# Roll layer by two images with VectorE's queue reordered and the exponentials summed on ScalarE, and attention's output bias added in the embedding

## Chip, cores and metric

The kernel runs on one core of one Trainium2 chip. The metric is the device time of one execution in microseconds. Before the change three executions took 1069.63, 1071.5 and 1072.02 us; the median is 1071.5.

## What is computed

Thirty-two images of 36 patches and 32 text tokens each give 32 x 68 = 2176 tokens of 256 features, fp32 throughout. Two layers follow, each an attention and a mixture of experts; this is the reference cut to what matters here:

```
h = patches(x) @ tok_W.T + tok_b ; h = concat(h, txt)            # embedding, 68 tokens an image
h = h + window_attention(layernorm(h)) @ Wo + bo                 # 16 heads, softmax
h = h + mixture_0(layernorm(h))                                  # 8 of 64 experts a token, and a shared one
x = layernorm(h)
z = softmax_over_tokens((x @ W_A.T) * 16 ** -0.5)                # 16 heads, one weight a token and head
v = x @ W_V.T
out[i] = sum over j <= i of z[(i - j)] * v[j]                    # "roll": a causal convolution over 68 tokens
h = h + out @ W_O.T + b_O
h = h + mixture_1(layernorm(h))                                  # 1 of 8 experts a token
```

## The kernel before

Tokens lie in 17 tiles of 128 rows. The residual h, the normalised xn and its transpose xT stay in SBUF. The program is a row of stages, each a block with one hand-written queue per engine; engines meet at the end of a block, and inside it they meet through semaphores only. Each engine executes its queue in order, so the order in which the calls are written is the order of the work.

**Embedding** (`embed_and_norm`). Four batches of 8 images (4, 4, 4 and 5 tiles). TensorE sums the patches, ScalarE moves the sums (L239), TensorE turns them into rows (L295), VectorE copies them to h (L326), measures (L329, L332) and normalises (L338), TensorE turns the result back (L305), ScalarE moves it to xT (L252). SyncE loads patches, text, constants and then attention's weights wq, wk, wv and biases, bo last (L220 to L224).

**Window attention** (`window_attention`). Units of one image and half of the heads, 64 in all, eight to a block. For each: scores on TensorE (L521), mask and maximum on VectorE (L566, L570), the subtraction on GpSimd (L425), the exponential on ScalarE (L618), turn and weighting on TensorE (L489, L504), reciprocal and normalisation on VectorE (L549, L553). In the first block VectorE adds bo to two tiles of h after each unit (`add_bias`, L545), and to the last tile at the end. The sum with the projection into h comes in the next stage.

**Roll layer** (`roll_layer`). Sixteen groups of two images, with a software pipeline over steps i: group g1 = i - 1 is normalised and projected to z and v, g2 = i - 2 is convolved through a discrete Fourier transform, the output tile of g3 = i - 3 is normalised for the last mixture, and VectorE combines the eight gathered expert rows of the tile that g = i will need. In one step:

- TensorE: forward transform of v of g2 in two parts, real and imaginary (L1610, called *forwards* here); turn of the incoming tile (L1583); z (*mix logits*, L1591); v (*values*, L1601); turn of the outgoing tile; inverse transform of g2 (*inversion*, L1635); turn of z of g1 (*turned mix*, L1616); projection of g2 (L1645, L1647); router logits of the outgoing tile (*choice*, L1668); forward transform of z (*forward mix*, L1622). For the groups 0, 1 and 15 matmuls without a use stand between these as fillers.
- VectorE: scale of the incoming tile (L1869); sum of the projection (L1889); measure of the outgoing tile (L1861, L1862); four *multiplications* of v's and z's transforms (L1901); scale of the outgoing tile; maximum of z and its subtraction (L1874, L1875); four combines (L1854); sum, reciprocal and multiply of z (L1880 to L1882); four more combines; measure of the incoming tile.
- ScalarE: root, normalisation (L1772) and move (L1778) of the incoming tile; root and normalisation of the outgoing one; move of z (L1751) and v (L1758) out of PSUM; move of the outgoing tile (L1783); exponential (L1787); moves of the inversion (L1744), of the turned z (L1791) and of its transform (L1798).
- GpSimd: the gathers of the expert rows, up to four tiles ahead. SyncE: stores of the outgoing rows.

The layer norm's root is computed as an exponential of a logarithm, so that ScalarE needs no change of tables within the layer.

## Time and profile before

| what | value |
|---|---|
| median of three executions | 1071.5 us |
| the profiled execution's own time | 1072.1 us |
| its span, first to last instruction | 1070.3 us |
| mean granted TensorE clock | 0.938 |
| TensorE, VectorE, ScalarE, GpSimd busy | 928.9, 591.7, 420.7, 523.0 us |
| embedding | 0 to 50.8 us |
| window attention | 50.8 to 232.5 us |
| first mixture | 232.5 to 634.7 us |
| roll layer, start with the shared expert | 634.7 to 678.3 us |
| roll layer, fifteen intervals between groups | 678.3 to 855.2 us |
| roll layer, end | 855.2 to 871.5 us |
| second mixture | 871.5 to 1070.3 us |

The stages run one after another, so what a stage loses or gains moves all that follows. The shares of busy time are means over stages with different limits; what sets the time of a stage is read from the queues within it. "Granted clock" is TensorE's: 1.00 is 2.4 GHz, 0.50 is 1.2 GHz, and values between are means over a window. An execution's own time is 1.8 us longer than the span: that part lies before the first and after the last instruction.

### The profile page before, as it was taken

To read this page: it belongs to the slowest core of one execution; us is meant where nothing else is said; L and a number is where in the kernel's file an instruction comes from. 1 tells how busy PE (TensorE), PEld (TensorE's weight loads), DVE (VectorE), ACT (ScalarE), POOL (GpSimd) and SP (SyncE) were. 2 spreads that over 40 slices of the span, in tenths; PEclk is the share of its full clock that TensorE was granted. 3 is DMA by queue.
4 is the path that set the end of the run, shared out by engine and by line. 5 is a ranking of instruction groups with operands and counts; after the bars stand their busy time and mean duration, and the time that the engine had idled before them with its cause. 6 is when DMAs were issued, how large, how long until landed. Compare 5 with 4: busy or idle time off the path is not lost. (4 is left out here: it accounts for less than half of the span.)

```text
span 1070.3 us, 29582 instructions
## 1 busy us (share of the span) xinstructions
PE 928.9 (87%) x10270; PEld 740.1 (69%) x10270; DVE 591.7 (55%) x1502; ACT 420.7 (39%) x1158; POOL 523.0 (49%) x714
## 2 busy tenths in 40 slices
PE   8689999987824999999999987889888945999996
PEld 6557777766823888888888876455555535888895
DVE  1678888866896677533333425687877551111111
ACT  2346676742424343343434421243433312332331
POOL 0055655620502777777677717777773002333332
PEclk9889999979968999999999999898998986999998
DMA  7010000002002988977788833354482046476650
GB/s 254 14 32 2 0 0 0 1 2 76 10 0 83 321 261 263 295 230 221 251 267 254 236 93 96 104 130 123 123 289 71 21 172 223 141 262 216 262 155 25
DMA packets 79820, 149.27 MB, mean 139 GB/s; under 512 B 18892, under 2 KB 53327, under 8 KB 75760
## 3 DMA queue, kind: packets, MB, share of 16 engines
q1 hardware_dynamic: 34768, 77.15, 21.4%
q0 software_dynamic: 17712, 47.88, 16.0%
q10 hardware_dynamic: 27248, 23.09, 6.4%
q8 instruction: 49, 0.80, 0.3%
q14 instruction: 43, 0.35, 0.1%
HBM read 200.22 MB, written 31.73 MB: 217 GB/s over the span
## 5 line engine op out<-in xcount | busy, mean ns | idle before, releaser
L1309 POOL DMA_INDIRECT x_x<-m_x_rows,x_idx x170 | 165.8, 975 | 74.6 <-issue 35.5
L1335 PE MATMUL x_pup<-x_xt,x_w 128*128 128x128 f32 (+1 forms) x2176 | 183.9, 251 | 0.0
L1335 PEld LDWEIGHTS x_pup<-x_xt,x_w 128*128 128x128 f32 (+1 forms) x2176 | 167.9, 165 | 5.8 <-issue 5.7
L1571 POOL DMA_INDIRECT rl_y<-m_y_rows,rl_idx x136 | 133.7, 983 | 45.6 <-issue 36.9
L1405 DVE TENSOR_TENSOR x_hid<-x_gate,x_pup 128x128 f32<-128x128 f32 x170 | 49.0, 288 | 148.0 <-ACT x_gate L1377 141.3
L1349 PE MATMUL x_pdown<-x_w,x_hid 128*128 128x256 f32 (+1 forms) x408 | 104.2, 389 | 0.2 <-DVE x_y L1412 0.2
L1373 ACT ACTIVATE x_xt<-x_pturn 128x256 f32<-128x256 f32 x170 | 65.2, 383 | 89.0 <-PE x_pturn L1320 86.1
L425 POOL TENSOR_TENSOR wa_probs<-wa_probs,wa_peak 68x544 f32<-68x544 f32 x64 | 70.8, 1106 | 59.5 <-DVE wa_peak L570 59.5
L2295 DVE TENSOR_TENSOR x_y<-x_pdown,x_b 128x256 f32<-128x256 f32 x21 | 8.9, 425 | 153.4 <-PE x_pdown L2251 153.4
L2281 ACT ACTIVATE x_hid<-x_pup,x_b 128x128 f32<-128x128 f32 (+1 forms) x200 | 52.7, 355 | 96.0 <-PE x_pup L2234 95.8
L1377 ACT ACTIVATE x_gate<-x_pup 128x128 f32<-128x128 f32 x170 | 47.1, 277 | 92.8 <-PE x_pup L1335 92.1
L1320 PE MATMUL x_pturn<-cst,x_x 128*128 128x128 f32 x340 | 68.0, 282 | 9.6 <-DMA x_x<-m_x_rows,x_idx 9.6
L1412 DVE COPY x_y<-x_pdown 128x256 f32<-128x256 f32 x170 | 71.3, 420 | 2.0 <-PE x_pdown L1349 0.5
L1320 PEld LDWEIGHTS x_pturn<-cst,x_x 128*128 128x128 f32 x340 | 45.3, 142 | 37.1 <-issue 13.1
L1854 DVE SCALAR_TENSOR_TENSOR h<-rl_y,m_wt,h 128x256 f32<-128x256 f32 x136 | 65.8, 484 | 3.8
L2190 POOL DMA_INDIRECT out_h<-x_y,m_ids_out x21 | 21.2, 1007 | 93.5 <-DVE x_y L2298 87.3
L618 ACT ACTIVATE wa_probs<-wa_probs 68x544 f32<-68x544 f32 x64 | 42.1, 658 | 51.7 <-POOL wa_probs L425 51.6
L1294 POOL COPY x_idx<-m_ids 128x1 uint32 (+1 forms) x170 | 37.2, 219 | 41.5 <-POOLq L902 40.5
L2234 PE MATMUL x_pup<-x_xt,late_w 128*128 128x128 f32 x384 | 48.2, 287 | 3.7 <-ACT x_xt L2271 1.9
L2234 PEld LDWEIGHTS x_pup<-x_xt,late_w 128*128 128x128 f32 x384 | 47.1, 202 | 6.2 <-issue 3.7
L1349 PEld LDWEIGHTS x_pdown<-x_w,x_hid 128*128 128x128 f32 (+1 forms) x408 | 48.1, 173 | 3.9 <-DVE x_hid L1405 0.6
L566 DVE TENSOR_TENSOR wa_probs<-wa_scores,cst 68x544 f32<-68x544 f32 x64 | 46.0, 718 | 8.1 <-PE wa_scores L521 5.8
(327 smaller groups left out, 1895.0 us busy)
## 6 DMA issues: line engine op xcount, KB each, us to landing
x_w<-in_experts SPq DMA_DIRECT2D x204, 384.0 KB
late_w<-in_w SPq DMA_DIRECT2D x28, 1024.0 KB, 12.3
m_y_rows<-x_y ACTq DMA_DIRECT2D x170, 128.0 KB
xT<-in_w SPq DMA_DIRECT2D x12, 1024.0 KB, 6.2
xn<-in_w SPq DMA_DIRECT2D x10, 1024.0 KB, 10.5
h<-in_w SPq DMA_DIRECT2D x10, 1024.0 KB, 14.6
m_x_rows<-xn SPq DMA_DIRECT2D x34, 128.0 KB, 1.8
x_x<-m_x_rows,x_idx POOLq DMA_INDIRECT x170, 4.7
```

The source lines that it names most:

```text
L425: nc.gpsimd.tensor_tensor(probs[:, slot4, :, :], probs[:, slot4, :, :], peak[:, slot2, :].unsqueeze(2).broadcast_to([S, HC, S]), ALU.subtr ...
L1309: nc.gpsimd.indirect_dma_start(x[:, s, :], None, x_rows, bass.IndirectOffsetOnAxis(ap=idx[:, s:s + 1], axis=0))\
L1320: mm = nc.tensor.transpose(pturn[:, bank, c * P:(c + 1) * P], x[:, s, c * P:(c + 1) * P], ident)
L1335: mm = nc.tensor.matmul(pup[rows:rows + wide, bank, m * P + side * wide:m * P + (side + 1) * wide], w[:, lane, first:first + wide], xt[:, ...
L1349: mm = nc.tensor.matmul(pdown[rows, s % 2, 0:D], hid[:, s, rows], w[:, lane, UP:W], start=True, stop=True)
L1373: nc.scalar.activation(xt[:, s, :], pturn[:, bank, 0:D], ACT.Copy).then_inc(turn_moved, 1)
L1405: nc.vector.tensor_tensor(hid[:, s, :], gate[:, s, :], pup[:, bank, P:2 * P], ALU.mult)\
L1412: nc.vector.tensor_copy(y[:, s, :], pdown[:, s % 2, 0:D]).then_inc(down_moved, 1)
L1571: nc.gpsimd.indirect_dma_start(y[:, t % YR, kk, :], None, y_rows, bass.IndirectOffsetOnAxis(ap=idx[:, n:n + 1], axis=0))\
L1854: nc.vector.scalar_tensor_tensor(h[:, t, :], y[:, t % YR, kk, :], wt[:, t, kk:kk + 1], h[:, t, :], ALU.mult, ALU.add).then_inc(added, 1)
L2234: mm = nc.tensor.matmul(pup[rows:rows + wide, s, half, to:to + wide], w1[l][:, c, first:first + wide], xt[:, s, at:at + wide], start=(c == ...
L2281: ins = nc.scalar.activation(hid[:, s, f, side * wide:(side + 1) * wide], pup[:, s, f // HB, at:at + wide], ACT.Gelu, bias=b1[:, l, f:f + 1])
```

## The change

It does four things.

1. The bias bo is loaded ahead of the attention weights, with a semaphore of its own, and VectorE adds it to h in the embedding: the tiles of a batch after the next batch is normalised, those of the last two batches after the last normalisation. It leaves `window_attention`.
2. In the roll layer ScalarE moves z out negated, VectorE finds the least in place of the greatest, and ScalarE computes exp(-z + least) in two instructions, one for each image, which also write the sums. VectorE's subtraction and sum go.
3. VectorE's step is reordered: two of the four multiplications come first, ahead of the scale; the other two behind it; the outgoing measure is followed by four combines; scale, least, two combines, reciprocal and multiply of z, two combines.
4. TensorE's and ScalarE's steps are reordered. TensorE issues the first forward behind the forward mix of the same group, the inversion ahead of the outgoing turn, and the choice last. ScalarE moves z and v earlier and the outgoing tile later.

VectorE in the middle of the roll layer, before (one step):

```order
L1874 TENSOR_REDUCE rl_zpeak<-rl_z 16x2
L1875 TENSOR_TENSOR rl_z<-rl_z,rl_zpeak 16x136
L1854 SCALAR_TENSOR_TENSOR h<-rl_y,m_wt,h 128x256 x4
L1880 TENSOR_REDUCE rl_zsum<-rl_z 16x2
L1881 RECIPROCAL rl_zsum<-rl_zsum 16x2
L1882 TENSOR_TENSOR rl_z<-rl_z,rl_zsum 16x136
L1854 SCALAR_TENSOR_TENSOR h<-rl_y,m_wt,h 128x256 x4
L1861 BN_STATS rl_stats<-h 128x6
L1862 BN_AGGR rl_mv<-rl_stats 128x2
L1869 SCALAR_TENSOR_TENSOR rl_shift<-rl_mv,rl_rstd 128x1
L1889 TENSOR_TENSOR h<-h,rl_pr 128x256
L1861 BN_STATS rl_stats<-h 128x6
```

and now, from the least of z on:

```order
L1883 TENSOR_REDUCE rl_zleast<-rl_z 16x2
L1861 SCALAR_TENSOR_TENSOR h<-rl_y,m_wt,h 128x256 x2
L1887 RECIPROCAL rl_zsum<-rl_zsum 16x2
L1888 TENSOR_TENSOR rl_z<-rl_z,rl_zsum 16x136
L1861 SCALAR_TENSOR_TENSOR h<-rl_y,m_wt,h 128x256 x2
L1868 BN_STATS rl_stats<-h 128x6
L1869 BN_AGGR rl_mv<-rl_stats 128x2
L1907 TENSOR_TENSOR rl_term<-rl_pf,rl_zf 68x512 x2
L1876 SCALAR_TENSOR_TENSOR rl_shift<-rl_mv,rl_rstd 128x1
L1907 TENSOR_TENSOR rl_term<-rl_pf,rl_zf 68x512 x2
L1895 TENSOR_TENSOR h<-h,rl_pr 128x256
L1868 BN_STATS rl_stats<-h 128x6
```

The subtraction and the sum are gone, the combines stand as 4, 2 and 2, and the multiplications as two pairs around the scale of the incoming tile.

TensorE from the turned mix of one group on, before:

```order
L1616 MATMUL rl_pz<-cst,rl_z 68x16 x2
L1645 MATMUL rl_pr<-late_b_o,cst 128x256
L1647 MATMUL rl_pr<-late_w_o,xT 128x256 x2
L1668 MATMUL rl_po<-late_wr,rl_x 128x8 x2
L1622 MATMUL rl_pz<-rl_zt,cst 68x32 x2
L1610 MATMUL rl_pf<-rl_v,cst 68x512 x2
L1583 MATMUL rl_pt<-cst,xn 128x128 x2
L1591 MATMUL rl_pz<-xT,late_w_a 16x136 x2
L1601 MATMUL rl_pv<-late_w_v,xT 68x256 x4
L1583 MATMUL rl_pt<-cst,xn 128x128 x2
L1635 MATMUL rl_po<-cst,rl_term 64x68 x32
```

and now:

```order
L1618 MATMUL rl_pz<-cst,rl_z 68x16 x2
L1647 MATMUL rl_pr<-late_b_o,cst 128x256
L1649 MATMUL rl_pr<-late_w_o,xT 128x256 x2
L1624 MATMUL rl_pz<-rl_zt,cst 68x32 x2
L1612 MATMUL rl_pf<-rl_v,cst 68x512
L1670 MATMUL rl_po<-late_wr,rl_x 128x8 x2
L1612 MATMUL rl_pf<-rl_v,cst 68x512
L1585 MATMUL rl_pt<-cst,xn 128x128 x2
L1593 MATMUL rl_pz<-xT,late_w_a 16x136 x2
L1603 MATMUL rl_pv<-late_w_v,xT 68x256 x4
L1637 MATMUL rl_po<-cst,rl_term 64x68 x32
L1585 MATMUL rl_pt<-cst,xn 128x128 x2
```

The choice (`rl_x`) has moved from the projection's end to behind the first forward, the forwards have come apart, and the outgoing turn stands behind the inversion.

VectorE at the end of the embedding, before:

```order
L332 BN_AGGR n_mv<-n_stats 128x2 x2
L334 RECIPROCAL n_rstd<-n_std 128x5
L338 TENSOR_SCALAR xn<-h,n_mv,n_rstd 128x256 x5
L207 UNCONDITIONAL_BRANCH
L542 UNCONDITIONAL_BRANCH
L578 MEMSET wa_vals 68x2304
L579 MEMSET wa_ones 68x48
```

and now:

```order
L338 BN_AGGR n_mv<-n_stats 128x2 x2
L340 RECIPROCAL n_rstd<-n_std 128x5
L344 TENSOR_SCALAR xn<-h,n_mv,n_rstd 128x256 x5
L325 TENSOR_TENSOR h<-h,late_b 128x256 x9
L207 UNCONDITIONAL_BRANCH
L551 UNCONDITIONAL_BRANCH
L581 MEMSET wa_vals 68x2304
L582 MEMSET wa_ones 68x48
```

Nine adds of the bias (`late_b`) stand between the last normalisation and the branch that ends the block.

The diff, without the lists of semaphores, the renamed tiles and the three waits for attention's weights that count 96 in place of 112:

```diff
@@ -217,11 +217,11 @@
                     if i == 1:
                         sp.dma_start(txt[:, :, :], a["txt"]).then_inc(txt_in, 16)
                         sp.dma_start(cst[:, :], a["consts"]).then_inc(consts_in, 16)
+                sp.dma_start(attn["bo"][:, :], a["bo"].broadcast_to([P, D])).then_inc(bo_in, 16)
                 for name in ("wq", "wk", "wv"):
                     sp.dma_start(attn[name][:, :, :], a[name]).then_inc(attn_in, 16)
                 for name in ("bq", "bk", "bv"):
                     sp.dma_start(attn[name][:, :], a[name]).then_inc(attn_in, 16)
-                sp.dma_start(attn["bo"][:, :], a["bo"].broadcast_to([P, D])).then_inc(attn_in, 16)
...
             def _(dve):
+                def add_bias(i):
+                    dve.wait_ge(bo_in, 16)
+                    dve.wait_ge(normed, BATCHES[i][1])
+                    for t in range(*BATCHES[i]):
+                        nc.vector.tensor_tensor(h[:, t, :], h[:, t, :], attn["bo"][:, :], ALU.add).then_inc(residual_biased, 1)
+
                 for i in range(NB):
                     lo, hi = BATCHES[i]
                     for n in range(lo, hi + 2):
@@ -337,6 +343,9 @@
                     for t in range(lo, hi):
                         nc.vector.tensor_scalar(xn[:, t, :], h[:, t, :], mv[:, t, 0:1], rstd[:, t:t + 1],
                                                 ALU.subtract, ALU.mult).then_inc(normed, 1)
+                    if i:
+                        add_bias(i - 1)
+                add_bias(NB - 1)
...
             def _(dve):
-                def add_bias(t):
-                    nc.vector.tensor_tensor(h[:, t, :], h[:, t, :], bo[:, :], ALU.add).then_inc(biased, 1)
-
...
@@ -571,16 +577,12 @@
                             .then_inc(peaked, 1)
                         if not (start and step < 3):
                             normalise(unit - 3, (step - 3) % 2, start and step < 5)
-                        if start:
-                            for t in range(2 * step, 2 * step + 2):
-                                add_bias(t)
...
                 blocks(dve, body)
-                add_bias(NT - 1)
                 for step in range(3):
...
                     outs = tiles_out(g3)
                     if has2:
-                        forward(g2, 0)
                         forward(g2, 1)
                     if g1 in FILLED:
                         fill_logits(g1, 4)
@@ -1715,25 +1716,26 @@
                         values(g1)
                     if has2 and not has1:
                         fill_values(g2, 4)
+                    if has2:
                         invert(g2)
+                    if has2 and not has1:
                         fill_values(g2, 3)
                         project(g2)
                     for t in outs:
                         turn("out", t)
                     if g1 in FILLED:
                         fill_values(g1, 4)
-                    if has2 and has1:
-                        invert(g2)
                     if has1:
                         turn_mix(g1)
                     if has2 and has1:
                         project(g2)
-                    for t in outs:
-                        choose(t)
                     if g1 in FILLED:
                         fill_values(g1, 2)
                     if has1:
                         forward_mix(g1)
+                        forward(g1, 0)
+                    for t in outs:
+                        choose(t)
                     if i == NG + 1:
                         fill_values(NG - 1, 10)
...
                     nc.scalar.activation(z[:, :, :].rearrange("m b s -> m (b s)"), pz[0:H, 0:GC], ACT.Copy,
-                                         scale=float(HD) ** -0.5).then_inc(z_moved, 1)
+                                         scale=-float(HD) ** -0.5).then_inc(z_moved, 1)
...
                 def exp(g):
-                    act.wait_ge(z_shifted, g + 1)
-                    nc.scalar.activation(z[:, :, :], z[:, :, :], ACT.Exp).then_inc(exped, 1)
+                    act.wait_ge(least_found, g + 1)
+                    for b in range(GI):
+                        ins = nc.scalar.activation(z[:, b, :], z[:, b, :], ACT.Exp, bias=zleast[:, b:b + 1], scale=-1.0,
+                                                   accum_out=zsum[:, b:b + 1])
+                    ins.then_inc(exped, 1)
...
                         move_turned("in", t)
+                    if has1:
+                        move_mix(g1)
                     if has2 and not has1:
                         move_out(g2)
                     if outs:
                         root("out", outs)
+                    if has1:
+                        move_values(g1)
+                    if outs:
                         normalise("out", outs)
-                    if has1:
-                        move_mix(g1)
-                        move_values(g1)
-                    for t in outs:
-                        move_turned("out", t)
                     if has1:
                         exp(g1)
                     if has2 and has1:
                         move_out(g2)
+                    for t in outs:
+                        move_turned("out", t)
                     if has1:
                         move_mix_turned(g1)
                         move_mix_forwarded(g1)
...
-                def mix_shift(g):
+                def mix_least(g):
                     dve.wait_ge(z_moved, g + 1)
-                    link(nc.vector.tensor_reduce(zpeak[:, :], z[:, :, :], AX.X, ALU.max))
-                    nc.vector.tensor_tensor(z[:, :, :], z[:, :, :], zpeak[:, :].unsqueeze(2).broadcast_to([H, GI, S]),
-                                            ALU.subtract).then_inc(z_shifted, 1)
+                    if g:
+                        dve.wait_ge(z_normed, g)
+                    nc.vector.tensor_reduce(zleast[:, :], z[:, :, :], AX.X, ALU.min).then_inc(least_found, 1)
 
                 def mix_norm(g):
                     dve.wait_ge(exped, g + 1)
-                    link(nc.vector.tensor_reduce(zsum[:, :], z[:, :, :], AX.X, ALU.add))
                     link(nc.vector.reciprocal(zsum[:, :], zsum[:, :]))
                     nc.vector.tensor_tensor(z[:, :, :], z[:, :, :], zsum[:, :].unsqueeze(2).broadcast_to([H, GI, S]),
...
-                def multiply(g):
+                def multiply(g, part):
                     s = g % 2
                     dve.wait_ge(zf_moved, g + 1)
                     if g >= 2:
                         dve.wait_ge(inverted, g - 1)
-                    for i, part, zpart in ((0, 0, 0), (2, 0, 1), (1, 1, 1), (3, 1, 0)):
+                    for i, zpart in (((0, 0), (2, 1)) if part == 0 else ((1, 1), (3, 0))):
...
                     outs, now = tiles_out(g3), tiles_in(i)
+                    if has2:
+                        multiply(g2, 0)
                     if has1:
                         scale("in", tiles_in(g1))
-                    if has2 and not has1:
-                        multiply(g2)
+                    if has2:
+                        multiply(g2, 1)
                     if outs:
                         add_projected(g3)
                         dve.wait_ge(proj_added, g3 + 1)
                     for t in outs:
                         measure("out", t)
-                    if has2 and has1:
-                        multiply(g2)
-                    if outs:
-                        scale("out", outs)
                     if i == 0:
                         shared(0, 7)
                         combine(0, 0, K0)
                         measure("in", 0)
                         shared(7, LATE + 2)
                         dve.wait_ge(sh_added, LATE)
-                    if has1:
-                        mix_shift(g1)
                     if now:
                         combine(now[-1], 0, K0 // 2)
+                    if outs:
+                        scale("out", outs)
+                    if has1:
+                        mix_least(g1)
+                    if now:
+                        combine(now[-1], K0 // 2, K0 - 2)
                     if has1:
                         mix_norm(g1)
                     if now:
-                        combine(now[-1], K0 // 2, K0)
+                        combine(now[-1], K0 - 2, K0)
                         measure("in", now[-1])
```

## Rows read from the trace of the kernel before

**Rows 1.** Windows of the roll layer's steps: us, busy of the five engines, PEclk, DMA share, GB/s
```profile
736.60:749.70 13.10, 12.30 (x101) 7.25 (x101) 9.47 (x24) 4.32 (x15) 9.99 (x11) 0.73 0.43 127
...
760.50:771.50 11.00, 9.45 (x101) 6.17 (x100) 9.13 (x24) 4.42 (x14) 8.56 (x9) 1.00 0.48 132
...
782.50:795.20 12.70, 11.16 (x101) 7.47 (x100) 9.34 (x25) 4.42 (x15) 9.65 (x11) 0.87 1.01 398
```

**Rows 2.** Timeline of VectorE in one step: start, us, engine, line, op, names
```profile
761.30 0.16 DVE L1869 SCALAR_TENSOR_TENSOR rl_shift<-rl_mv,rl_rstd 128x1 f32<-128x1 f32 x1 [0.60 <-ACT rl_rstd L1766]
...
765.78 0.28 DVE L1874 TENSOR_REDUCE rl_zpeak<-rl_z 16x2 f32<-16x136 f32 x1 [0.83 <-ACT rl_z L1751]
766.10 0.29 DVE L1875 TENSOR_TENSOR rl_z<-rl_z,rl_zpeak 16x136 f32<-16x136 f32 x1
...
768.29 0.28 DVE L1880 TENSOR_REDUCE rl_zsum<-rl_z 16x2 f32<-16x136 f32 x1
...
768.79 0.29 DVE L1882 TENSOR_TENSOR rl_z<-rl_z,rl_zsum 16x136 f32<-16x136 f32 x1
```

**Rows 3.** Timeline of TensorE in the same step
```profile
758.12 0.24 PE L1616 MATMUL rl_pz<-cst,rl_z 16*68 16x16 f32 x2 [0.96 <-DVE rl_z L1882]
...
759.69 0.51 PE L1668 MATMUL rl_po<-late_wr,rl_x 128*128 128x8 f32 x4
760.05 0.41 PE L1622 MATMUL rl_pz<-rl_zt,cst 68*68 68x32 f32 x4
760.30 1.91 PE L1610 MATMUL rl_pf<-rl_v,cst 68*68 68x512 f32 x4
762.15 0.44 PE L1583 MATMUL rl_pt<-cst,xn 128*128 128x128 f32 x2
763.06 0.64 PE L1591 MATMUL rl_pz<-xT,late_w_a 128*16 128x136 f32 x4 [0.47 <-ACT xT L1778]
763.62 1.94 PE L1601 MATMUL rl_pv<-late_w_v,xT 128*68 128x256 f32 x8
...
766.01 2.12 PE L1635 MATMUL rl_po<-cst,rl_term 68*64 68x68 f32 x64
769.13 0.24 PE L1616 MATMUL rl_pz<-cst,rl_z 16*68 16x16 f32 x2 [1.00 <-DVE rl_z L1882]
```

**Rows 4.** Timeline of ScalarE in the same step
```profile
761.49 0.60 ACT L1772 ACTIVATE xn<-h,rl_shift,rl_rstd 128x256 f32<-128x256 f32 x1 [0.23 <-DVE rl_shift L1869]
...
765.66 0.59 ACT L1758 ACTIVATE rl_v<-rl_pv 68x512 f32<-68x512 f32 x1
...
766.42 0.32 ACT L1787 ACTIVATE rl_z<-rl_z 16x136 f32<-16x136 f32 x1
```

**Rows 5.** Timeline of the layer's last forward and the multiplications behind it
```profile
854.98 1.91 PE L1610 MATMUL rl_pf<-rl_v,cst 68*68 68x512 f32 x4
...
856.17 2.48 DVE L1901 TENSOR_TENSOR rl_term<-rl_pf,rl_zf 68x512 f32<-68x512 f32 x4 [5.95 <-PE rl_pf L1610]
```

**Rows 6.** Windows of attention, eight units each, columns as in rows 1
```profile
57.83:82.80 24.97, 21.09 (x332) 14.63 (x336) 22.39 (x43) 13.64 (x28) 14.95 (x17) 0.94 0.01 2
82.80:102.87 20.07, 19.45 (x408) 14.32 (x397) 17.57 (x33) 13.61 (x32) 12.26 (x17) 1.00 0.01 3
102.87:123.44 20.57, 20.38 (x417) 15.11 (x416) 17.77 (x32) 14.30 (x33) 12.25 (x18) 1.00 0.00 0
```

**Rows 7.** The add's line: count, ns at least, median, most; then the embedding's end; then two adds
```profile
L545 DVE TENSOR_TENSOR h<-h,late_b x17: 410/434/851, 59.2 to 224.8; 128x256 f32<-128x256 f32 x17
...
47.23 1.71 DVE L338 TENSOR_SCALAR xn<-h,n_mv,n_rstd 128x256 f32<-128x256 f32 x5
...
48.43 2.09 ACT L252 ACTIVATE xT<-emb_pn 128x256 f32<-128x256 f32 x5 [1.52 <-PE emb_pn L305]
...
50.79 0.64 POOL L419 COPY wa_xb<-xT 128x544 f32<-128x544 f32 x1 [35.95 <-POOLq L207]
...
59.22 0.75 DVE L545 TENSOR_TENSOR h<-h,late_b 128x256 f32<-128x256 f32 x2
```

22 lines of the change are left out of this document (11 added, 11 removed).

## Prediction, before the result was known

> **What bounds the kernel now.** I began with the page's busy shares, which say little here: the change touches three places only: the embedding, the window attention and the roll layer. So the question is which engine's queue is late last in each. I then cut the trace at the roll layer's steps (there are sixteen groups of two images, so fifteen intervals from one group to the next, 176.9 us in all). Eight intervals take 10.8 to 11.0 us at a granted clock of 1.00 of 2.4 GHz; five take 12.5, 13.1, 12.7, 12.6 and 13.0 us at 0.73 to 0.87 on average; the first and the last, 12.9 and 12.7 us at 1.00, carry the filling of the pipeline and the fillers [rows 1]. In the full-clock step VectorE is the one that sets the pace: it idles only twice, 0.60 us for ScalarE's root and 0.83 us for the moved z [rows 2]. TensorE's single long wait is the 1.00 us ahead of the turned mix, for VectorE's last z multiply; it also waits 0.47 us for xT [rows 3]. GpSimd's gathers are no bound: they run ahead and end over 20 us before the last combine, which is why VectorE never waits for them.
>
> In attention the first eight units of the softmax take 24.97 us and the next eight 20.07, later ones 20.57 [rows 6]. VectorE is busy for 22.39 of those first 24.97 us, which is where the bias adds stand. At the end of the embedding VectorE ends its last normalisation at 48.94 (47.23 + 1.71) and ScalarE its last move at 50.52 (48.43 + 2.09); GpSimd, which waits for no data there, begins attention at 50.79, so all engines pass the block's end together, 0.27 us after the last one [rows 7].
>
> **The bias adds.** Seventeen adds leave attention, sixteen of them from the first eight units. If units ran from the first at the later pace, the first sixteen would take 2 x 20.57 = 41.1 us and not 45.0 (24.97 + 20.07), 3.9 us less [rows 6]. I take 3.0, since the first four units also wait for the first scores, which no add causes. The bounds are 2 us (the units right after the adds already catch up, 20.07 against 20.57) and 3.9.
>
> Eight of the adds are hidden in the embedding: VectorE waits for TensorE between batches there, 3.2 us and 1.4 us, and four adds take four times 0.34 plus 0.07, about 1.4 us. Nine adds come after the last normalisation and are hidden by nothing but ScalarE's moves. An add took 410 ns at the least, 434 in the median and 851 at most [rows 7]; the second of a pair adds 0.34 us (0.75 - 0.41), so nine take 3.1 us, so VectorE ends at 48.94 + 3.1 = 52.1 instead of waiting from 48.94, and the block's end moves from 50.5 to 52.1: 1.6 us later. All engines wait for that. The same nine adds at the 851 ns of the longest would take 7.7 us and cost 6.1 us. Nothing runs on GpSimd then: it had been idle for 35.95 us when attention began [rows 7]. So I keep the short value, with 1.5 and 6.1 as the ends.
> The Trainium skill (SBUF — State Buffer, "Who interferes with whom") says that a VectorE instruction with two SBUF inputs contends with a GpSimd instruction that reads SBUF; by that rule the adds lose what they suffered in attention when they move to the embedding, and by the 851 ns without the rule the net would be a loss; the spread of 410 to 851 ns agrees with it.
>
> The bias's own load moves ahead of wq, wk and wv on SyncE's queue, by one DMA. Its consumer comes first at about 33 us, the weights' at 50.8; loads issued before 15 us landed within 12.4, so this costs nothing. Net of the two stages: -3.0 + 1.6 = -1.4 us.
>
> **The roll layer, VectorE's side.** Each step loses the subtraction (0.29) and the sum (0.27), with their hand-overs 0.6 us, out of 11.0 - 0.60 - 0.83 = 9.6 us of work [rows 2]: 9.0 us are left. The first half of the multiplications stands ahead of the scale, so that the 0.60 us are covered, and the second part of the combine is split. If VectorE alone counted, steps would be 9.0 us. It does not.
>
> **The roll layer, TensorE's side.** Call the start of the turned mix 0. In the kernel before it is followed by projection, choice, forward mix, and the first forward starts at 2.18 (760.30 - 758.12) [rows 3]. The choice, 0.36 us (760.05 - 759.69), moves behind it, so now it starts at 1.82. A forward's result reaches VectorE 1.19 us after its start (854.98 to 856.17) [rows 5], at 3.0. VectorE, after two combines and a measure, is ready at about 1.6, and sits idle for 1.4 us: its queue is in order, and behind the waiting multiplication stands the scale of the next normalisation, whose root is ready at about 2.8. Two multiplications are busy for 1.28 us [rows 5], and the next instruction starts just before they end, so I take 1.2 and the scale starts at 4.2. From there every link is in the trace: scale to normalise 0.19 (761.30 to 761.49) [rows 2, 4], normalise to turn 0.66, turn to mix logits 0.91, logits to values 0.56, values and one turn 2.39 (763.62 to 766.01), inversion 2.1, then the next turned mix [rows 3]. The sum is 4.2 + 0.19 + 0.66 + 0.91 + 0.56 + 2.39 + 2.1 = 11.0 us. That is the period of before. The wait of 1.0 us ahead of the turned mix goes, since VectorE has z ready in time, and what is late next is the scale: TensorE has issued its second forward by 3.9 (choice 0.36 and two forwards of 0.86 after 1.82) and waits until 5.05 for the normalised tile, 1.15 us where it waited for almost nothing.
>
> **The exponentials.** They become two of 16x68, each with an accumulated sum, which the trace does not show. The nearest row is one of 16x136 at 0.32 us [rows 4]; two cost between 0.4 (each a little over half) and 1.3 (each 0.32 and the same again to write the sum). ScalarE moves the values 2.04 us after their start (763.62 to 765.66), at 8.55, normalises the outgoing tile at 9.05 and reaches the exponentials at 9.55 [rows 3, 4]. I take 0.32 each, the whole of that row: z is summed at 10.2, the reciprocal follows (0.2 us) and the turned mix may start 0.34 us after its multiply (768.79 to 769.13) [rows 2, 3], at 10.75, before TensorE comes to it at 11.0. At 1.3 us it would be 11.4, 0.4 a step over fifteen steps, 6 us. Below 0.9 us it costs nothing; the negated scale and the reduce to the least cost what they did.
> So at full clock I put the roll layer at no change, -1 to +6 us with the exponentials' bounds.
>
> **The clock.** It fell to half (1.2 GHz) three times in the fifteen steps, once for a short stretch (12.7 us in place of 11.0) and twice for longer ones (12.5 and 13.1); with the shorter step after each, a fall cost 1.5 us or 3.4 us, 8.3 in all [rows 1]. Each fall came soon after the wait ahead of the turned mix, but most such waits brought none [rows 1, 3]. The change removes this wait and puts a longer one, 1.15 us and then 0.5, around the turn. I keep three falls, and price the other numbers as rivals.
>
> **Sum.** -3.0 + 1.6 + 0.0 = -1.4 against the profiled execution's own 1072.1, 1070.7; that execution is 0.6 above the median of the three runs, so 1070.1.
>
> **Rivals.**
> VectorE's side wins and the falls go. For it: the only wait beside which the clock fell disappears, and if the choice or the scale come earlier than in my walk, the next bound is the z chain at 10.75 down to 10.4 (9.0 of work and 1.4 of waiting). Against: nine links, all from rows, give 11.0. Without the falls 1070.1 - 8.3 = 1062; with 0.3 a step also, 1057.
> The other side, a lower clock: the new wait on TensorE, 1.15 us between the second forward and the turn, with 0.5 us after it, brings more falls. TensorE is now the bound, so none of a fall is absorbed by VectorE's slack; at 1.5 to 3.4 us each, two more falls of 2.8 turn the net into +4 (1076), four more into 1081. It decides from the second extra fall. For it: the waits in a row grow from 1.0 to 1.65 us. Against: the engine had been idle for 0.5 us at that place without a fall.
> The change does nothing but move adds: the attention gain is 2.0 and the tail 1.6 or more, the exponentials are dear (+0.1 to 0.4 a step): 1071.1 to 1077.
>
> **How the numbers follow.** The forecast has 0.42, the faster rival 0.26, the lower clock 0.24, the dear exponentials 0.08. What cannot be told from no change is 0.2% or 2.1 us, so 1069.4 to 1073.6. The forecast's own range is 1068 to 1073: of its 0.42 some 0.14 fall below 1069.4 and 0.02 above 1073.6. The faster rival gives nearly all of its 0.26, a total of 0.40; slower is 0.02 + 0.23 + 0.05 = 0.30; 0.30 remains. The range 1060 to 1081 takes in the missing falls and four more falls, but not 0.3 a step on top of the first or a fall in most steps.
>
> **What would show it.** In the profile after: full-clock intervals of 10.9 to 11.1 us; TensorE's wait ahead of the turned mix gone and one of about 1.1 us ahead of the incoming turn; VectorE idle 1.4 us ahead of its first multiplication, for TensorE's forward; two exponentials of 0.2 to 0.35 us; nine adds of 0.41 us behind the last normalisation and TensorE's first projection at 52.4; the ninth unit's mask 1 to 2 us earlier than 82.8. I am wrong if steps are under 10.7 us at full clock, if the adds are hidden or if the clock falls in none or in more than five of the fifteen steps.

## The result, and the profile after

| | before | after |
|---|---|---|
| median | 1071.5 us | 1087.12 us |
| executions | 1069.63, 1071.5, 1072.02 | 1080.59, 1087.12, 1087.44 (a further one 1092.93) |
| the profiled execution's own time | 1072.1 us | 1080.59 us |
| its mean granted clock | 0.938 | 0.919 |

The ratio is 1.0149, with a 95% interval of 1.0076 to 1.0222: the change made the kernel 1.5% slower in these executions. The forecast was 1070.1 us with a range to 1081. Twenty later executions of the same kernel (experiments 13 and 16 below) show that this is the upper of two levels: ten of them took 1064 to 1071 us and ten 1087 to 1096. A ratio leaves out executions that lie over 1.5% above the kernel's fastest; for a kernel with two levels it therefore speaks of the lower one, and the text gives the others beside it.

**The embedding and attention came out near the sum.** VectorE at the end of the embedding, the masks of the first and the ninth unit in attention, and then TensorE's first projection:

```profile
47.33 1.71 DVE L344 TENSOR_SCALAR xn<-h,n_mv,n_rstd 128x256 f32<-128x256 f32 x5
48.95 3.10 DVE L325 TENSOR_TENSOR h<-h,late_b 128x256 f32<-128x256 f32 x9
...
59.39 0.72 DVE L572 TENSOR_TENSOR wa_probs<-wa_scores,cst 68x544 f32<-68x544 f32 x1 [4.33 <-PE wa_scores L530]
...
80.13 0.72 DVE L572 TENSOR_TENSOR wa_probs<-wa_scores,cst 68x544 f32<-68x544 f32 x1 [0.18 <-POOL wa_probs L434]
```
```profile
52.38 2.15 PE L469 MATMUL wa_job<-xT,late_w 128*128 128x272 f32 x4 [2.18 <-PEq L207]
```

The nine adds take the 3.1 us of the forecast, the projection starts at 52.38 (forecast 52.4), and the first eight units take 20.74 us where they took 24.97 [rows 6]. The first mask is 1.56 us later than before, the ninth 2.67 earlier, and the last mask of attention, at 220.8, is 1.9 earlier: the forecast was 1.4.

**The roll layer at full clock** is also near the walk. TensorE in one step of the kernel after:

```profile
711.52 1.05 PE L1612 MATMUL rl_pf<-rl_v,cst 68*68 68x512 f32 x2
712.42 0.51 PE L1670 MATMUL rl_po<-late_wr,rl_x 128*128 128x8 f32 x4
712.78 1.06 PE L1612 MATMUL rl_pf<-rl_v,cst 68*68 68x512 f32 x2
714.76 0.44 PE L1585 MATMUL rl_pt<-cst,xn 128*128 128x128 f32 x2 [0.92 <-ACT xn L1774]
715.67 0.64 PE L1593 MATMUL rl_pz<-xT,late_w_a 128*16 128x136 f32 x4 [0.47 <-ACT xT L1780]
716.23 1.95 PE L1603 MATMUL rl_pv<-late_w_v,xT 128*68 128x256 f32 x8
718.11 2.13 PE L1637 MATMUL rl_po<-cst,rl_term 68*64 68x68 f32 x64
720.17 0.44 PE L1585 MATMUL rl_pt<-cst,xn 128*128 128x128 f32 x2
720.58 0.14 PEld L1618 LDWEIGHTS rl_pz<-cst,rl_z 16*68 16x68 f32 x2 [0.22 <-DVE rl_z L1888]
720.59 0.24 PE L1618 MATMUL rl_pz<-cst,rl_z 16*68 16x16 f32 x2
```

VectorE in the same step:

```profile
712.72 1.28 DVE L1907 TENSOR_TENSOR rl_term<-rl_pf,rl_zf 68x512 f32<-68x512 f32 x2 [1.44 <-PE rl_pf L1612]
713.92 0.14 DVE L1876 SCALAR_TENSOR_TENSOR rl_shift<-rl_mv,rl_rstd 128x1 f32<-128x1 f32 x1
...
720.06 0.15 DVE L1887 RECIPROCAL rl_zsum<-rl_zsum 16x2 f32<-16x2 f32 x1 [0.65 <-ACT rl_z L1790]
```

And the first image's exponential on ScalarE:

```profile
719.26 0.34 ACT L1790 ACTIVATE rl_z<-rl_z,rl_zleast 16x68 f32<-16x68 f32 x1
719.50 0.18 ACT L1790 ACTIVATION_READ_ACCUMULATOR rl_z<-rl_z,rl_zleast 16x1 f32 x1
```

VectorE sits 1.44 us ahead of its first multiplication (forecast 1.4), the scale behind it is late, and TensorE waits 0.92 us ahead of the incoming turn (forecast 1.15), then 0.47; the wait of [rows 3] ahead of the turned mix is gone, though its weight load (`PEld`) still waits 0.22 us for z: z and TensorE now arrive nearly together. The step is 10.85 us (forecast 11.0, before 11.00). The exponentials are dearer than I took: 0.34 and 0.18 for each image, and 0.77 us from the first start (719.26) to the last end (719.84 + 0.19) instead of 0.64.

**The loss is in the clock.** Windows of three steps of the kernel after: one at full clock, one with a short fall, one of the last seven before the last interval:

```profile
709.74:720.59 10.85, 9.46 (x102) 6.20 (x101) 8.41 (x23) 4.82 (x18) 8.22 (x9) 1.00 0.50 130
720.59:733.09 12.50, 11.11 (x101) 6.88 (x100) 8.44 (x23) 4.84 (x18) 9.45 (x11) 0.86 0.45 128
...
783.62:797.26 13.64, 12.24 (x102) 7.46 (x101) 8.42 (x23) 4.82 (x18) 10.29 (x12) 0.75 0.97 327
```

and, in the same columns, windows laid along the granted clock:

```profile
760.90:767.80 6.90, 5.86 (x24) 2.99 (x26) 5.00 (x13) 1.93 (x6) 5.38 (x6) 0.52 0.37 103
767.80:774.60 6.80, 6.32 (x82) 4.42 (x78) 3.53 (x10) 3.01 (x13) 5.28 (x6) 0.99 0.49 147
774.60:781.40 6.80, 5.89 (x24) 3.02 (x26) 4.85 (x13) 1.83 (x6) 5.09 (x6) 0.51 0.33 99
781.40:788.20 6.80, 6.35 (x82) 4.43 (x78) 3.50 (x10) 2.96 (x13) 5.16 (x6) 0.98 0.79 165
```

Three falls of 3.4 us (from 692.7, 726.8 and 750.7 us; each costs 1.6 us) are followed by seven of 6.8 us. From 760.9 to 849.7 the clock is in turn at 1.2 GHz for 6.8 us and at 2.4 for 6.8 us, and the steps take 13.62 to 13.66 us, just as long as both together. So each fall finds the same instructions as the one before. In such a step:

```profile
786.69 1.05 PE L1612 MATMUL rl_pf<-rl_v,cst 68*68 68x512 f32 x2
788.67 0.69 PE L1585 MATMUL rl_pt<-cst,xn 128*128 128x128 f32 x2 [0.92 <-ACT xn L1774]
789.83 1.09 PE L1593 MATMUL rl_pz<-xT,late_w_a 128*16 128x136 f32 x4 [0.47 <-ACT xT L1780]
790.85 3.68 PE L1603 MATMUL rl_pv<-late_w_v,xT 128*68 128x256 f32 x8
794.46 2.50 PE L1637 MATMUL rl_po<-cst,rl_term 68*64 68x68 f32 x64
```
```profile
796.41 0.15 DVE L1887 RECIPROCAL rl_zsum<-rl_zsum 16x2 f32<-16x2 f32 x1 [3.09 <-ACT rl_z L1790]
```

The fall begins at the wait ahead of the turn and slows logits (1.09 for 0.64), values (3.68 for 1.94) and a part of the inversion; VectorE waits 3.09 us for the exponentials, which come that much later. The fifteen intervals from the first turned mix (675.58) to the last (863.51) take 187.9 us, against 174.7 before (677.28 to 852.01). Without falls they would take 163.4, as experiment 12 shows. The falls cost 24.5 us: three of 1.6 and seven of 2.8. Before they cost 8.3. The execution of 1087.12 us, the median, has no trace; what its further 6.5 us are is not shown, and a row of long falls that begins earlier would give them (see experiment 16).

### The profile page after: what moved, and what is told of

Same layout as the page of the kernel before. It is cut to its first block and busy times, and to the rows that moved or that the text cites. A ratio compares the mean times of both kernels' runs of the same rounds, so it can differ in the third digit from the quotient of the medians.

```text
span 1078.8 us, 29649 instructions
## 1 busy us (share of the span) xinstructions
PE 945.2 (88%) x10270; PEld 747.5 (69%) x10270; DVE 577.9 (54%) x1470; ACT 428.7 (40%) x1206; POOL 519.0 (48%) x714
## 5 line engine op out<-in xcount | busy, mean ns | idle before, releaser
L434 POOL TENSOR_TENSOR wa_probs<-wa_probs,wa_peak 68x544 f32<-68x544 f32 x64 | 69.9, 1092 | 58.5 <-DVE wa_peak L576 58.5
L1322 PEld LDWEIGHTS x_pturn<-cst,x_x 128*128 128x128 f32 x340 | 45.5, 143 | 36.1 <-issue 13.1
L1907 DVE TENSOR_TENSOR rl_term<-rl_pf,rl_zf 68x512 f32<-68x512 f32 x64 | 40.8, 679 | 29.0 <-PE rl_pf L1612 29.0
```

The lines of the kernel that those rows point to most:

```text
L434: nc.gpsimd.tensor_tensor(probs[:, slot4, :, :], probs[:, slot4, :, :], peak[:, slot2, :].unsqueeze(2).broadcast_to([S, HC, S]), ALU.subtr ...
L1322: mm = nc.tensor.transpose(pturn[:, bank, c * P:(c + 1) * P], x[:, s, c * P:(c + 1) * P], ident)
```

## The experiments

Times are medians, with the lowest and highest execution in brackets; the interval of the ratio is at 95%. The kernel before had a median of 1072.4 to 1073.9 us beside them, and 67 executions of it lay between 1067.1 and 1078.6. "Filler" is a bf16 matmul of 128x512 whose result nobody reads, as the kernel has them already in its first and last steps.

**1. Fill the wait (and the same in the kernel before: 6).**

```
 (1)                if has1: fill_logits(g1, 4 if g1 in FILLED else 3)
                    for t in tiles_in(g1): turn("in", t)
                    if has1: fill_logits(g1, 1)
 (6, before)        if has1 and g1 not in FILLED: fill_values(g1, 3)
                    if has1: turn_mix(g1)
```

> The changed kernel with three filler matmuls in TensorE's wait ahead of the incoming turn and one ahead of the mix logits in every step of the roll layer (the fillers of the groups 0, 1 and 15 stay). Theory: the whole loss is TensorE's clock. The new wait of 0.92 us brings the falls (half clock for 6.8 us in each of the last steps, which take 13.65 us where full-clock steps take 10.85). With the wait filled the falls go, the fifteen intervals take 10.8 to 11.1 us each, about 165 in place of 188 us, and the kernel takes 1059 to 1064 us. Rival: the long steps come from the exponentials and their accumulator reads on the z chain, and the clock only follows; then fillers add up to 0.1 us a step and the kernel stays at 1081 to 1089 us.

> The kernel before with three filler matmuls ahead of the turned mix in the steps that had none, where TensorE waits 1.0 us for VectorE's z. Theory: the three falls of the clock in the roll layer came from that wait; they go, all steps take 11.0 us, and 8 us are gained: 1062 to 1065 us. Rival: the falls come from the small matmuls of the inversion, not from the wait, and stay: 1070 to 1073 us.

Experiment 1: 1057.41 us (1055.47 to 1059.31), ratio 0.9853 (0.9832 to 0.9873); no fall from 675 to 859 us, and every step from the third to the last but one 10.85. TensorE ahead of the turn:

```profile
713.16 0.81 PE L1657 MATMUL rl_pz<-m_chosen_b,m_before_b 128*128 128x512 bf16 x3
714.25 0.44 PE L1585 MATMUL rl_pt<-cst,xn 128*128 128x128 f32 x2 [0.27 <-ACT xn L1774]
```

The kernel before with its own wait filled: 1063.45 (1062.01 to 1063.89), ratio 0.9907 (0.989 to 0.9923), no fall, the fifteen intervals 166.5 us. The matmuls that do nothing take 29.7 us off the result's 1087.1 (some 9 off the lower level of experiments 13 and 16, by the ratios), and 9.6 off the kernel before. Both theories held against their rivals, though the first time came out below its range of 1059 to 1064: the falls come from TensorE's waits.

**2 and 3. The two halves of the change alone.** Experiment 2 is the kernel before with `add_bias` in the embedding; experiment 3 has the new roll layer with the old embedding and attention.

> The kernel before with the bias adds alone moved into the embedding. Theory: the embedding ends 1.5 us later (52.3 in place of 50.8) and attention is 3.4 us shorter, as in the changed kernel's trace; 1.9 us are gained by the stage's end, and the kernel takes 1069 to 1071 us. Rival: the clock's falls in the roll layer depend on when it begins, and the shift of 1.9 us changes their number: any of 1064 to 1076 us with the gain in attention the same.

> The changed roll layer alone, with the bias adds in attention as before. Theory: it carries the whole loss: 1.9 us above the changed kernel, 1083 to 1091 us, with a fall of the clock in at least six of the fifteen steps. Rival: the falls were set off by the shift of the stage's start; then it has about three as before, and takes 1070 to 1075 us.

The bias alone: 1069.53 (1068.96 to 1075.94), ratio 0.9977 (0.9954 to 1.0000), so a gain of 0 to 4.9 us by the interval. Its roll layer has four falls in the profiled execution in place of three, and the fifteen intervals take 175.5 us for 174.7, so the shift of the start matters little there. The roll layer alone: 1088.99 (1084.88 to 1096.65), ratio 1.0148 (1.0092 to 1.0204). Its profiled execution (1092.22) has twelve falls in the fifteen intervals. Both theories held: the whole loss lies in the roll layer.

**4. The scale back ahead of the multiplications.**

```
                    if has1: scale("in", tiles_in(g1))
                    if has2: multiply(g2, 0)
                    if has2: multiply(g2, 1)
```

> The incoming tile's scale goes ahead of the first multiplication, as before; no filler is added. Theory (TensorE's 0.92 us wait ahead of the incoming turn comes from the scale queued behind the multiplication, and it is what starts the falls): that wait shrinks to under 0.3 us, a wait of 0.5 to 0.9 us for the z chain comes back ahead of the turned mix, full-clock steps take 10.4 to 10.7 us, and the clock falls at most four times, as in the kernel before: 1056 to 1066 us. Rival (a shorter step brings falls whatever waits there are): a fall in most steps, 1075 us or more. Rival (the step is bound elsewhere, by the z chain): full-clock steps stay at 10.85.

1057.9 (1055.75 to 1059.82), ratio 0.985 (0.9813 to 0.9888). The incoming turn waits for nothing now, 0.71 us has come back ahead of the turned mix, and steps take 10.43 us:

```profile
712.13 0.38 PE L1585 MATMUL rl_pt<-cst,xn 128*128 128x128 f32 x2
...
718.63 0.24 PE L1618 MATMUL rl_pz<-cst,rl_z 16*68 16x16 f32 x2 [0.71 <-DVE rl_z L1888]
```

The theory held. The fifteen intervals hold a single fall, from 781.3 us, and that has another cause, on VectorE:

```profile
782.76 1.00 DVE L1861 SCALAR_TENSOR_TENSOR h<-rl_y,m_wt,h 128x256 f32<-128x256 f32 x2 [3.28 <-DMA rl_y<-m_y_rows,rl_idx]
```

and behind it on TensorE:

```profile
784.21 0.30 PE L1618 MATMUL rl_pz<-cst,rl_z 16*68 16x16 f32 x2 [3.76 <-DVE rl_z L1888]
```

GpSimd issues a tile's eight gathers in as long as the step takes (first gathers of two tiles, below), so the gathers keep no lead; and at 770.36 to 772.6 us SyncE issues four loads of 1 MB each for the next stage:

```profile
760.22 1.25 POOL L1573 DMA_INDIRECT rl_y<-m_y_rows,rl_idx  x1 [0.30 <-issue]
...
770.65 1.25 POOL L1573 DMA_INDIRECT rl_y<-m_y_rows,rl_idx  x1 [0.30 <-issue]
```

**5. The same with fillers:** `if has1: fill_values(g1, 4 if g1 in FILLED else 2)` ahead of the turned mix.

> The same order with two fillers ahead of the turned mix in every step. Theory: no fall between 676 and 860 us, steps 10.4 to 10.7 us: 1051 to 1057 us, at or below the 1057.4 of the kernel after with fillers ahead of the turn. Rival (the fillers stand in the z chain's way, 0.5 us of them against a wait of 0.5 to 0.9): steps 10.9 or more, 1058 us or more.

1059.63 (1052.59 to 1061.39): over the expected range. Steps are 10.43, but one is again 13.51 us, with 3.31 us of VectorE's for a gather, and a fall follows. The fillers make no difference that these runs can tell, and the expectation missed: neither its time nor its absence of falls came.

**9 and 10. The four loads apart,** without and with those fillers.

```
-                    if g == NG - 8: (four sp.dma_start in a row)
+                    if NG - 8 <= g < NG - 4: (s, w and name by g)
+                        sp.dma_start(w[:, s, :, :], a[name][GUESSED[s]]).then_inc(weights_in, 16)
```

> The scale ahead of the first multiplication, and the four loads of the next stage's weights (1 MB each, issued together at 770.4 us there) issued one in each of four groups. Theory (the 3.28 us wait of VectorE for a gather at 779.5 us, behind which TensorE waited 3.76 and the clock fell for 6.8 us, comes from the four loads in a row in front of the gathers, which at a step of 10.43 us have no slack left over GpSimd's 10.43 us for eight issues): no step over 12 us before the last, about 3.1 us and the fall's 1.5 less than the 1057.9 of that order alone: 1052 to 1055 us. Rival (the gathers are late by GpSimd's issue rate): the wait is only spread over the steps, 1056 to 1059 us.

> The same with two fillers ahead of the turned mix in every step. Theory: every step 10.4 us and no fall from 676 to 850 us: 1050 to 1055 us, with less spread than without the fillers. Rival (the fillers do nothing where the wait ahead of the turn is gone): the same time as without them.

9: 1053.27 (1051.70 to 1053.61), ratio 0.9812 (0.9782 to 0.9843). The wait for the gather is gone, one short fall is left. 10: 1052.10 (1051.62 to 1055.39), ratio 0.9805 (0.9775 to 0.9835), no fall up to 852 us. A step of 10 while a load is under way:

```profile
780.47:790.89 10.42, 9.63 (x101) 6.42 (x102) 8.63 (x23) 4.95 (x17) 7.98 (x9) 1.00 0.77 228
```

Both came out within their ranges, and the row of loads was the cause of the wait. That the fillers help here isn't shown; the two overlap.

**7. One exponential instead of two.** The kernel after with the subtraction and the sum back on VectorE:

```
+                    nc.scalar.activation(z[:, :, :], z[:, :, :], ACT.Exp).then_inc(exped, 1)
+                    nc.vector.tensor_tensor(z, z, zleast ..., ALU.subtract)     (zleast is the maximum here)
+                    link(nc.vector.tensor_reduce(zsum[:, :], z[:, :, :], AX.X, ALU.add))
```

> The kernel after with the exponentials undone: one exponential of 16x136, VectorE subtracts and sums again (0.6 us more for it in each step, some 0.7 us less on ScalarE). Theory (the order of VectorE's and TensorE's work makes the wait ahead of the turn, and the exponentials have no part): full-clock steps 10.8 to 11.0, TensorE waits 0.8 to 1.0 us ahead of the turn, a fall in most of the last eight steps, 1080 to 1093 us. Rival (the dear exponentials, two of 0.335 us with 0.185 us behind each, make the slowdown): the falls are at most four, 1062 to 1073 us.

This is where the two levels first showed: six executions at 1062.8 to 1067.7, one at 1075.0, four at 1088.9 to 1095.8. Neither expectation fits. The long falls are there without the new exponentials (thirteen in the profiled execution, 1094.11 us), but, by the times, not in every execution.

**13 and 16. The kernel after again,** unchanged, on two chips.

> The kernel after, unchanged, timed beside the others. The kernel after with one exponential took 1063 to 1068 us in six of eleven executions, 1075 in one and 1089 to 1096 in four: two levels. Theory (the kernel after is on the upper level always): all executions 1080 to 1093 us. Rival (it has the two levels too, and the three executions so far fell on the upper by luck): a third or more of the executions under 1072 us.

> The kernel after, unchanged, on another chip. So far it gave 1080.6 to 1092.9 us in four of four executions, its roll layer alone 1084.9 to 1096.7 in four of four, and on a third chip 1064.0 to 1070.1 in six of twelve and 1089.2 to 1095.9 in the other six. If the level is drawn anew in each execution, alike everywhere: again a third to two thirds on the upper level. If it hangs on the chip: nearly all executions on one level.

13: 1064.0, 1064.7, 1065.1, 1065.7, 1066.2 and 1070.1 in six executions, 1089.2 to 1095.9 in six. 16: 1064.4, 1066.6, 1069.8 and 1070.6 in four, 1087.1 to 1094.6 in four. So 13's rival held, and 16 found the same shares on another chip. For the lower level alone the ratios are 0.9945 (0.9924 to 0.9966) and 0.994 (0.9914 to 0.9966); over all their executions the medians are 1079.65 and 1078.82, against 1072.36 and 1073.93 before. The profiled execution of 13, along its granted clock:

```profile
704.00:707.40 3.40, 3.40 (x10) 1.61 (x12) 2.91 (x8) 0.66 (x3) 2.49 (x4) 0.54 0.30 89
707.40:738.20 30.80, 26.62 (x293) 17.70 (x294) 22.31 (x59) 13.84 (x49) 23.48 (x25) 1.00 0.49 129
738.20:741.60 3.40, 3.40 (x12) 1.63 (x13) 2.88 (x8) 0.66 (x4) 2.79 (x3) 0.53 0.43 119
741.60:772.30 30.70, 26.53 (x293) 17.59 (x292) 22.25 (x59) 13.76 (x48) 23.39 (x25) 1.00 0.50 129
```

Here every third step has a fall, four in all, and steps take 12.42, 10.87 and 10.85 us in turn. In 16's profiled execution (1070.57) this goes on to 786 us; one more short fall comes at 807, and at 817 the other kind begins. The step with the fall that ends at 786, and the first step of the long row:

```profile
776.81:789.32 12.51, 11.11 (x101) 6.87 (x101) 8.44 (x23) 4.83 (x18) 9.46 (x11) 0.86 0.98 326
812.58:826.21 13.63, 12.24 (x101) 7.44 (x101) 8.42 (x23) 4.82 (x18) 0.00 (x0) 0.75 0.08 28
```

So the kernel after has a short fall in every third step until, at some step, a row of long falls begins; in the four profiled executions that have it (the result's, 3, 7 and 16) it lasts until the last group's step, which has the kernel's own fillers. In three of the four (the result's, 3 and 16) the row has a forerunner: the last short fall comes two steps after the one before it and not three, 23.9 us and not 34.1, and the long row begins in the very next step; in 7 it follows the falls at the layer's start. Where the short falls stay three steps apart (8, 11, 13, 14) no row follows. How early it begins goes with the time: 1094 us where it begins at 692 (7), 1092 at 730 (3), 1081 at 761 (the result), 1071 at 817 (16), and 1064 where it never does (13); 7 and 3 are neighbours of the kernel after, not the same kernel. By 3 and the result, a row from about 740 would give the 1087 of the median (an estimate).

**8. Fillers in the first eight groups only.**

> The kernel after with fillers ahead of the incoming turn and the mix logits in the first eight groups (and in the last, which always had them), none in groups 8 to 14. Theory (the falls come from each step's own wait): no fall to about 760 us, then one in most steps, each 2.8 us: five to seven, 1070 to 1078 us. Rival (the row of falls has to be started by the waits of the first steps and keeps itself going): none or one fall after 760 us, 1057 to 1062 us.

1062.55 (1060.82 to 1077.97), ratio 0.9916 (0.9886 to 0.9946) without the slowest execution. The theory missed, and its rival by one fall: in the profiled execution groups 8 to 14, unfilled, had two short falls and no row of long ones, and only two of ten executions are above 1068 (1074.4 and 1078.0). So an unfilled wait does not bring a long row by itself. The two longer times may be rows that began late; no trace shows it.

**11, 12 and 14. Which wait, and how much of it.** One filler ahead of the logits; three ahead of the turn only; one ahead of the turn only.

```
 (11)  turn("in", t) ; if has1: fill_logits(g1, 1)
 (12)  if has1: fill_logits(g1, 4 if g1 in FILLED else 3) ; turn("in", t)
 (14)  if has1: fill_logits(g1, 4 if g1 in FILLED else 1) ; turn("in", t)
```

> The kernel after with one filler ahead of the mix logits in every step and none ahead of the incoming turn (the second of the two waits, 0.47 us, is partly filled; the first, 0.92 us, stays). Theory (the first and longer wait makes the falls): falls as in the kernel after, 1076 to 1092 us. Rival (it is the two waits with only the turn between them): few falls, 1058 to 1066 us.

> The kernel after with three fillers ahead of the incoming turn in every step and none ahead of the mix logits. Theory (the first wait makes the falls): none or one fall, 1056 to 1061 us. Rival (the second wait counts as well): three falls or more, 1065 us and over.

> The kernel after with one filler ahead of the incoming turn in every step: the same single filler that ahead of the mix logits left four short falls and 1064.9 us. If how much TensorE works in a step decides, the same again: three to five falls, 1062 to 1068 us. If the longer wait decides, and it still has 0.7 of its 0.92 us: as the kernel after, 1076 us or more. If any break in it is enough: none or one fall, 1057 to 1060 us.

11: 1064.92 (1063.46 to 1066.48), four short falls. 14: 1065.57 (1063.01 to 1066.76), four short falls. 12: 1058.11 (1057.44 to 1058.98), none, and 163.4 us for the fifteen intervals, as expected. In 12 the wait ahead of the turn is down to 0.27 us and the one ahead of the logits is as it was:

```profile
714.22 0.44 PE L1585 MATMUL rl_pt<-cst,xn 128*128 128x128 f32 x2 [0.27 <-ACT xn L1774]
715.13 0.64 PE L1593 MATMUL rl_pz<-xT,late_w_a 128*16 128x136 f32 x4 [0.47 <-ACT xT L1780]
```

My theory for 11, that the longer wait alone counts, fell: one filler has the same effect at either place. Ten executions with one filler show no upper level, where the unchanged kernel shows it in 14 of 24. It takes more than one filler to be rid of the short falls as well.

**15. What the exponentials are worth,** in the fastest kernel, whose step hangs on z:

> The fastest kernel so far (scale ahead of the first multiplication, two fillers ahead of the turned mix, weight loads one at a time; 1052.1 us, steps of 10.43) with one exponential of 16x136 and the subtraction and the sum on VectorE again. In it the chain through z sets the step. If two exponentials of 0.335 us with 0.185 us behind each are dearer than one of 0.29 with a sum of 0.28 on VectorE (and 0.3 us more for the subtraction ahead): steps 10.3 to 10.4, 1050 to 1052 us. If they are cheaper, since the subtraction is in the chain too: 10.5 to 10.8, 1053 to 1058 us.

1055.95 (1054.38 to 1059.11) with steps of 10.74 us, against 1052.10 and 10.43. So the two exponentials save 0.31 us a step although they are dearer: the chain grows by some 0.45 us on ScalarE (0.77 for 0.32) and is rid of the subtraction (0.29), the sum (0.28) and their hand-overs. The second alternative held.

**17. The fastest kernel again,** beside 16 on its chip.

> The fastest kernel, unchanged (scale ahead of the first multiplication, two fillers ahead of the turned mix, weight loads one at a time), beside the kernel after on the same chip. Theory: no wait that starts a fall, so one level, 1050 to 1056 us, with no execution over 1060. Rival: it has a second level that four executions missed: one of them 1070 us or more.

1051.62 (1050.65 to 1055.74), ratio 0.9794 (0.9769 to 0.9818): 2% faster than the kernel before, with one level in all eight executions of 10 and 17, as the theory had it.

## Why the prediction was wrong

- **The bias** (forecast -3.0 and +1.6, together -1.4): right. Traced +1.6 and -3.5, together -1.9, and -2.5 by the ratio of experiment 2 (0 to -4.9). The short value of an add was the right choice: 419 to 424 ns each where GpSimd is idle, against up to 851 in attention [rows 7].
- **VectorE's and TensorE's step at full clock** (forecast 11.0): right within 0.15. The walk from the turned mix at 709.74 holds to 0.03 us up to the values (716.23, so 6.49 against 6.52); what came out shorter is the rest of it, values, inversion and outgoing turn, 4.36 us for 4.49. TensorE's wait ahead of the turn is 0.92 and not 1.15 because the forwards and the choice end at 4.1 and not 3.9; it ends where the walk has it, so it changes no step. Over the fifteen intervals the change is worth 163.4 against 166.5 us, -3.1, of which 0.7 is the first interval; I had 0.
- **The exponentials** (0.32 each, 0.64 together): 0.77 us, since each is followed by a read of the accumulator of 0.18. That is below the 0.9 up to which they were to cost nothing. The step is no longer than the walk, but the weight load of the turned mix waits 0.22 us for z, so little was left; whether shorter exponentials would shorten this step was not tried.
- **"I keep three falls": this step failed.** I took the falls as separate events with a price each and carried their number over, though I had myself moved the wait that they followed, made it two waits with only the turn between them, and made TensorE the engine that sets the step. No row carried their number over. There are ten falls at 24.5 us in the result's profiled execution instead of three at 8.3, +16.2. With -3.1 at full clock the intervals are +13.1 or so longer; -1.7 ahead of the first turned mix (677.28 to 675.58), -0.7 from the last one to the second mixture's first matmul (22.36 to 21.70 us) and -2.3 behind it, in the second mixture (its low clock at the start lasts 23.9 us and not 27.3, which can give up to 1.7 of it), make it the +8.5 between the profiled executions. Experiments 1 and 12 show the cause by taking it away, 4 by undoing one line of VectorE's order. Had the executions fallen on the lower level, the time would have lain in the range, by luck: the four short falls there cost 6.6 us, near the 8.3 that I carried over, and come by another wait.
- **The rival "a lower clock"** (0.24) named the mechanism, the place (between second forward and turn) and TensorE's missing slack rightly. It had four more falls, at 1081, as its end. Seven more came in the profiled execution, and they don't come one by one: where a step with a fall is as long as the low and the full stretch together (13.65 us), the next fall meets the same wait.
- **The faster rival** (0.26) was right on one thing: 10 of 24 executions end at 1064 to 1071, below before. In 13's profiled one the fifteen intervals take 170.0 us instead of 174.7: -3.1 at full clock, and four short falls at 6.6 us for three at 8.3. It did not see that the scale, not the choice, was what to move.

What stays open: why a row of long falls begins in one execution and not in another. The first eight executions of the new roll layer (four of the result, four of experiment 3) were all on the upper level, and then ten of twenty; if each is drawn with even chances, eight of eight is 1 in 256, which speaks for a part of the chip or the moment in it and shows none. Why the kernel before never showed such a level (none of 70 executions is above 1078.6), though its TensorE idles more in a step (1.55 us of 11.00 against 1.39 of 10.85), isn't shown either. Its waits stand further apart, 1.0 ahead of the turned mix and 0.47 five microseconds later; that is an argument and no experiment.

## What to carry to other kernels

Before moving a wait on TensorE, ask where the granted clock fell before and what kept the falls few; if TensorE is about to set the pace, fill the new wait with matmuls that do nothing, or put what it waits for (here one small scale, 0.15 us) ahead of the long work in the queue of the engine that makes it. A change that touches the clock wants more than three executions: this one has two levels some 25 us apart. And when a step gets shorter, look at what had slack by the old length: here four loads in a row, hidden at 11.0 us, cost 3.3 us at 10.4.

## What the runs showed of the hardware

- The granted clock and a periodic program can run with one common period: 6.8 us at 1.2 GHz and 6.8 us at 2.4, with steps of 13.65 us, for up to 13 steps on end (experiment 7); or 3.4 us at 1.2 GHz every 34.1 us, with three steps of 12.42, 10.87 and 10.85.
- It came with waits of 0.92 and 0.47 us in a step of 10.85 of which TensorE is busy for 9.46, and not in every execution; without the wait of 0.92 (experiments 1, 12) there was no fall.
- An exponential of 16x68 with an accumulated sum takes 0.34 us and is followed by a read of the accumulator of 0.18; one of 16x136 without takes 0.29 to 0.32.
- GpSimd issues an indirect gather every 1.25 to 1.55 us, eight in 10.43 us, which is as long as the shortest step here; that they are this layer's next bound is likely and not tried.
- The record of a single filler can be missing from the trace while its weight load is there (at 704.10 and 714.95 us in experiment 11).
